# A recurrent layer with a gated FFN: two W2 pieces taken one by one, and the C matrices prepared before the W matrices

**Trace summary.** How to read it: one execution, slowest core, us unless ns; L and a number is a source line. 1 busy time by engine, 2 the same in 40 slices (tenths; PEclk the granted TensorE clock), 3 DMA queues, 4 the chain that set the end, 5 groups by cost and what they waited for, 6 DMA issues and landing times.

```text
span 3973.1 us, 62623 instructions; the slowest of 8 cores (3951.7 to 3973.1 us)
## 1 busy us (share of the span) xinstructions
PE 3080.3 (78%) x21760; PEld 2222.2 (56%) x21760; DVE 2196.7 (55%) x4122; ACT 1114.7 (28%) x2022; POOL 22.1 (1%) x46
## 2 busy tenths in 40 slices
PE   2401587988878887988888888988888788888887
PEld 1201266574747566574747566574747566564766
DVE  5680075564738466574738476564737475664401
ACT  3201322323323222323323222323223222323222
POOL 0010000000000000000000000000000000000000
PEclk9855698998989998998989999998989899999999
DMA  5776457574846667474847667574847657564866
GB/s 139 174 167 145 133 196 255 163 241 142 275 156 229 210 198 243 165 249 144 267 163 238 204 195 254 170 233 162 269 143 253 213 186 239 191 234 163 272 196 197
DMA packets 409237, 800.99 MB, mean 202 GB/s; under 512 B 50528, under 2 KB 50528, under 8 KB 406880
## 3 DMA queue, kind: packets, MB, share of 16 engines
q1 hardware_dynamic: 361184, 738.26, 57.0%
q10 hardware_dynamic: 41984, 41.95, 3.0%
q0 software_dynamic: 5760, 16.78, 2.8%
HBM read 755.01 MB, written 58.72 MB: 205 GB/s over the span
## 4 chain that ended last, share of the span: by engine, by line
PE 59%; DMA 31%; issue 3%; DVE 3%; ACT 3%; ACTq 0%; SPq 0%; DVEq 0%; POOL 0%; POOLq 0%
DMA wslot<-sc_w 17%; PE PB L786 15%; PE PB L564 12%; PE PA L847 7%; PE PB L696 6%; PE PB L847 6%; PE PA L696 5%; DMA wslot<-sc_b 4%; DMA wslot<-sc_c 3%; DMA h<-W 3%; PE PA L828 3%; PE PB L828 3%; DMA sc_w<-h 2%; DMA out<-xsl 2%; PE PB L426 2%
## 5 line engine op out<-in xcount | busy, mean ns | idle before, releaser
L786 PE MATMUL PB<-xnf,wslot 128*128 128x256 bf16 x8192 | 936.3, 278 | 72.4 <-DMA wslot<-sc_w 70.5
L786 PEld LDWEIGHTS PB<-xnf,wslot 128*128 128x128 bf16 x8192 | 815.4, 100 | 192.5 <-issue 81.1
L796 ACT ACTIVATE h<-PB,b_tab 128x256 bf16<-128x256 f32 x1024 | 485.8, 474 | 605.5 <-PE PB L786 569.8
L847 PE MATMUL PA<-h,wslot 128*128 128x256 bf16 x2048 | 289.6, 314 | 131.8 <-DMA wslot<-sc_w 131.8
L876 DVE SCALAR_TENSOR_TENSOR s_b<-xnf,d_tab,s_b 128x256 f32<-128x256 bf16 x256 | 124.0, 484 | 482.4 <-ACT g_b L860 461.9
L564 PE MATMUL PB<-xsre,wslot 128*128 128x512 bf16 x1024 | 268.7, 410 | 101.0 <-DMA wslot<-sc_c 78.1
L847 PEld LDWEIGHTS PA<-h,wslot 128*128 128x128 bf16 x2048 | 227.9, 112 | 193.5 <-issue 139.8
L696 PE MATMUL PB<-xnf,wslot 128*128 128x512 bf16 x1024 | 262.8, 422 | 79.9 <-DMA wslot<-sc_b 79.9
L426 PE MATMUL PB<-ident,s_b 128*128 128x128 f32 x256 | 62.1, 424 | 308.4 <-ACT s_b L418 214.4
L719 DVE TENSOR_TENSOR xsre<-vv,cS 128x512 bf16<-128x512 bf16 x128 | 88.6, 692 | 369.9 <-ACT vv L707 357.9
L828 PE MATMUL PA<-h,wslot 128*128 128x256 bf16 x2048 | 233.9, 272 | 45.2 <-ACT h L796 41.6
(11 more groups left out here) (93 smaller groups left out, 3063.4 us busy)
## 6 DMA issues: line engine op xcount, KB each, us to landing
wslot<-sc_w SPq DMA_DIRECT2D x256, 2048.0 KB, 12.1
wslot<-sc_b SPq DMA_DIRECT2D x32, 2048.0 KB, 17.7
wslot<-sc_c SPq DMA_DIRECT2D x32, 2048.0 KB, 10.7
xsl<-x SPq DMA_DIRECT2D x32, 1024.0 KB, 5.7
out<-xsl ACTq DMA_DIRECT2D x32, 1024.0 KB, 9.3
h<-W POOLq DMA_DIRECT2D x8, 1024.0 KB, 15.2
sc_w<-h SPq DMA_DIRECT2D x8, 1024.0 KB, 8.2
h<-W POOLq DMA_DIRECT2D x32, 256.0 KB, 4.4
```

The source lines that it names most:

```text
L786: inst = nc.tensor.matmul(bank[:, 0:256], pslot(jw)[:, kk * 1024 + ml * 128: kk * 1024 + (ml + 1) * 128], xnf_p[:, kk * NSUP + sub * NSUB: ...
L796: ev = S(lambda m2=mi, b=bank: nc.scalar.activation(h1[:, m2 * NSUB:(m2 + 1) * NSUB], b[:, 0:256], AF.Relu, bias=b1_tab[:, m2:m2 + 1]))
L847: inst = nc.tensor.matmul(w2bank[m], pslot(jw)[:, kl * 1024 + m * 128: kl * 1024 + (m + 1) * 128], h1[:, (q * 8 + kl) * NSUB: (q * 8 + kl ...
```

**Starting point.**

- time, median of 2 runs: 3971.13 us (3965.17 to 3977.08)
- profiled execution: its own time / span of its slowest core: 3974.19 us / 3973.1 us
- mean granted clock of TensorE on that core: 0.895
- busy: PE / DVE / ACT: 3080.3 us (78%) / 2196.7 us (55%) / 1114.7 us (28%)
- DMA: 800.99 MB, mean 202 GB/s
- chain that ended last, by engine: PE 59%, DMA 31%, issue 3%, DVE 3%, ACT 3%
- of it, loads of W pieces / B pieces / C pieces into slots: 17% / 4% / 3%

**Reference program.**

```python
xn = layernorm(x)                                   # x: 8 x 8192 x 1024, f32
# recurrent part
Lambda = exp(-exp(nu_log) + 1j*exp(theta_log))
Bu = einsum('ph,blh->blp', (B_re + 1j*B_im)*exp(gamma_log)[:, None], xn)
xs = scan(x_t = Lambda*x_{t-1} + Bu_t)              # complex, along the tokens
s  = einsum('hp,blp->blh', C_re + 1j*C_im, xs).real + D*xn
# FFN gate: 1024 -> 4096 -> 1024
g  = silu(relu(xn @ W1 + b1) @ W2 + b2)
return x + s*g
```

**Patch.** Two edits. In W2 the pieces q = 2 and q = 3 were waited for together and used together, bank by bank; now each piece is waited for, used for all eight banks, and given back by itself, and the Silu of a bank follows its matmuls of piece 3. At the start, the C matrices are prepared before W1 and W2, and the loads of C pieces are let go as soon as C is prepared; the loads of W pieces are let go after `w_prep`, as they were.

```diff
-                for q in range(2):
+                for q in range(4):
                     jw = w2p[sub][q]
                     pump()
                     piece_wait(jw)
                     inst = None
+                    gm = 0
                     for m in range(CH):
...
                                 start=(q == 0 and kl == 0),
-                                stop=False, skip_group_check=True)
-                    gm = TE.inc(inst)
-                    piece_done(jw, gm)
-                jw2, jw3 = w2p[sub][2], w2p[sub][3]
-                pump()
-                piece_wait(jw2)
-                piece_wait(jw3)
-                gm2 = 0
-                for m in range(CH):
-                    inst = None
-                    for q, jw in ((2, jw2), (3, jw3)):
-                        for kl in range(CH):
-                            inst = nc.tensor.matmul(
...
                                 stop=(q == 3 and kl == CH - 1),
                                 skip_group_check=True)
-                    gm2 = TE.inc(inst)
-                    SX(TE, gm2)
-                    new_gev[sub][m] = S(
...
-                piece_done(jw2, gm2)
-                piece_done(jw3, gm2)
+                        if q == 3:
+                            gm = TE.inc(inst)
+                            SX(TE, gm)
+                            new_gev[sub][m] = S(
...
+                    if q < 3:
+                        gm = TE.inc(inst)
+                    piece_done(jw, gm)
...
         if k == 0:
-            w_prep()
-            SX(WST[0])
-            SX(WST[1])
             bc_prep([(cre_d, sc_c[0], 1.0), (cim_d, sc_c[1], -1.0)],
                     h1, CI * NSUB)
-            for chx in BST + WST:
+            for chx in BST:
+                chx.wait(nc.sync)
+            pump_hold.discard("cre")
+            pump_hold.discard("cim")
+            pump()
+            w_prep()
+            for chx in WST:
                 chx.wait(nc.sync)
             pump_hold.clear()
             pump()
```

More of the change, by code:

```diff
@@ L834, in build_program @@
                                 start=(q == 0 and kl == 0),
-                                stop=False, skip_group_check=True)
-                    gm = TE.inc(inst)
-                    piece_done(jw, gm)
-                jw2, jw3 = w2p[sub][2], w2p[sub][3]
-                pump()
-                piece_wait(jw2)
-                piece_wait(jw3)
-                gm2 = 0
-                for m in range(CH):
-                    inst = None
-                    for q, jw in ((2, jw2), (3, jw3)):
-                        for kl in range(CH):
-                            inst = nc.tensor.matmul(
[L848 to L853, removed]
                                 stop=(q == 3 and kl == CH - 1),
                                 skip_group_check=True)
-                    gm2 = TE.inc(inst)
-                    SX(TE, gm2)
-                    new_gev[sub][m] = S(
[L859 to L862, removed]
-                piece_done(jw2, gm2)
-                piece_done(jw3, gm2)
+                        if q == 3:
+                            gm = TE.inc(inst)
+                            SX(TE, gm)
+                            new_gev[sub][m] = S(
+                                lambda bnk=w2bank[m], mm=m:
+                                nc.scalar.activation(
+                                    g_b[:, mm * NSUB:(mm + 1) * NSUB], bnk,
+                                    AF.Silu, bias=b2_tab[:, mm:mm + 1]))
+                    if q < 3:
+                        gm = TE.inc(inst)
+                    piece_done(jw, gm)
                 for jj, b in enumerate(ppb):
```

**Estimate beforehand.** The prediction took TensorE, where the change acts, to be bounded by weight pieces coming into three slots. Its terms, -132 - 55 - 40 + 12 = -215 us, gave 3756 us, taken as 3765 us for small returning waits, range 3700 to 3850 us.

**Effect.** The edit saved 6.6% of the run time.

| | before | after |
|---|---|---|
| time, median | 3975.1 us | 3714.31 us |
| ratio of the times | | 0.9345 (0.9334 to 0.9355) |
| profiled execution: its own time / span of its slowest core | 3974.19 / 3973.1 us | 3714.74 / 3713.7 us |
| mean granted clock on that core | 0.895 | 0.909 |
| DMA, mean | 202 GB/s | 216 GB/s |

The kernel became 6.5% faster, 261 us by the medians. The spans of the two profiled executions differ by 259.4 us. The start is compared first. From the trace after: a line of TensorE's timeline for C and one for B of step 1, then the chain that ended last, which answers to the earlier trace rows (start, length, what).

What follows compares the result with a forecast made beforehand.

Steps and rivals of the forecast that it cites:

- The wait for two pieces: In W2, TensorE's wait on the third piece for the fourth, 4.1 us per sub-step, goes: -132 us.
- The slow matmuls behind the wait: W2's PA half takes 289.6 us against 228.8 for PB; most of the 61 us is won back: -55 us.
- The wait for C: Earlier third slot starts the second sub-step's second C piece sooner; half of TensorE's 78.1 us wait counted: -40 us.
- The start: C prepared before W: second B piece lands at 511 us, where Bu of step 1 started at 499: +12 us.
- The strongest case against it, that transfers set the pace: Transfers, not slot release, set the pace; waits return at later pieces, start's 12 us remain: about 3990 us; within 2%: 0.09.

**Why the prediction was right, and which terms were off.**

The prediction was 3765 us (3700 to 3850); the kernel takes 3714.31 us. The main cause of the gain is that each of the last two W2 pieces (2 MB of weights each) is now a unit of its own, in two ways that count about the same: TensorE starts on the third piece while the fourth is landing, and the third slot is refilled while TensorE works on the fourth. With both the ratio is 0.9345. With the first alone (waits apart, slots given back together) it is 0.9635, with the second alone (slots apart, both waited for) 0.9681, both with the new start, which alone gave 1.0002. Worked out with the 3957.64 us of the chip they ran on, that is 259 us for both, 144 and 126 us for one: additive within the intervals of the ratios, which reach 12 to 14 us to either side for the two single ones.

- **The wait for two pieces, -132 us: right.** The forecast was that TensorE would no longer wait on the third W2 piece for the fourth. That wait was 131.8 us before and is 0 now. A piece keeps TensorE busy for 7 us and the wait was 4.1 us on average (7.5 at the longest), so the work on the third piece covers it.
- **The slow matmuls behind the wait, -55 us: right, some 11 us too small.** TensorE works 899.6 us on W2's matmuls instead of 965.5, 65.9 less. One half of the pair's matmuls had taken 61 us more than the other (289.6 against 228.8); all of that came back, and 5 us more, where 55 were counted. After a wait of 2.2 us the granted clock was 0.80 over the next 8.65 us in the sub-step read; in the changed kernel, without the wait, it is 1.00 throughout.
- **The wait for C, -40 us: mis-sized.** The third slot comes free earlier, and so the second C piece is loaded earlier. The step that failed was to count only half of the wait, because VectorE and ScalarE would end soon after. They did not stand in the way: the idle time before C fell from 78.4 to 0.7 us, outside the start. With the third slot given back late it was 78.5 us again.
- **W1, not in the sum.** Its wait fell from 72.4 to 48.5 us. With slots given back one by one the output store lands in 4.8 us (median) and not in 8.7 to 9.3, and a W1 load behind it in the queue is issued sooner. That is not the whole cause, for the wait also fell, to 41.5 us, with the slots given back together, where the store took 8.7 us. The waits that went are those for the fourth W1 piece of the second sub-step: 11 of them, 20.8 us in all, before; none in the changed kernel; one of 2.8 us with the slots given back together. There TensorE comes to that piece about 3 us later in each step, since the transposes ahead of it wait and take longer (150.0 us in all instead of 100.1), which is enough to cover a wait of 1.3 us per step on average. With TensorE made to wait for both pieces again the transposes take hardly longer than before (106.5 us) and the W1 wait is 37.8 us, so there the earlier store is enough. How the two share in the changed kernel no run shows.
- **The transposes, not in the sum, +39 us.** In the first sub-step TensorE now comes to the end of W2 before VectorE has done its scan, and ScalarE's Silu, which writes over the scan's scratch, waits for that. The transposes wait 23.4 us more, and take 16.1 us more (57.7 for 41.6 us), the granted clock being 0.67 in the one stretch of transposes that was read. With TensorE made to wait for both pieces again, these costs shrank to 64.3 and 42.2 us. So a part of the wait that went away had been hiding VectorE's scan; only the rest was gain. That is also the largest part of why making TensorE wait for both pieces cost 133 us and not the 182 us forecast from its rows.
- **The start, +12 us: right by the trace, not resolved by the times.** B of step 1 begins 11.5 us later in the changed kernel, as the sum of C and W in a row had it (its second piece was to land at 511 us and landed at 510.9). That it fits so closely is luck: C was done 13.6 us sooner than reckoned (270.8 for 284.4 us), and W's loads took some 10 us longer (227 for 217). The new start alone gave a ratio of 1.0002 (0.9982 to 1.0023).
- **The strongest case against it, that transfers set the pace, fell.** The same 800.99 MB go through at 216 GB/s instead of 202; before, in the sub-step read, the DMA had stood at 1 GB/s in the last 7 us of the work on the pair.

The terms now, read from the trace: -131.8 - 65.9 - 77.7 - 23.9 + 39.5 + 11.5 = -248.3 us of the 259.4 us between the spans. Smaller items (3.8 us of the B wait, 9.1 us of the matmuls of B and C) bring it to 261 us, 2 us from the spans. The forecast before rounding was -215 us. It was near partly by luck: what was too small or missing (C by 38 us, W1 by 24, the slow matmuls by 11, the smaller items by 13) was met in part by one term in the other direction that was missing too, the transposes with 39 us. Without those 39 us the time would have come to about 3675 us, an estimate from these terms, which is below the stated range.

The Trainium skill ("Perfetto Trace Analysis", section "Optimization Strategy") says that a gap that keeps repeating can mean too little SBUF for the next tile. Here the same three slots were enough: the two gaps closed when each slot was waited for and given back by itself.

**What to carry to other kernels.**

Where pieces go through a ring of slots, let each piece be waited for, used and given back by itself; taking two at a time costs twice, once in front (the first waits for the second) and once behind (the next load starts a piece later). Price a wait by its idle time plus the slow matmuls that the rows show behind it, and then ask which engine would have been waited for next: that one takes a part of the gain back. Moving work that is one long chain to another place at the start gains nothing if the piece that is needed last still comes last.

**What the runs showed of the hardware.**

Before the change TensorE waited 32 times on a W2 piece, 2.2 to 7.5 us each and 131.8 us in all. After the wait of 2.23 us that was read, the granted clock was 0.80 over the next 8.65 us (changed kernel: 1.00); after one of 2.5 us, where both pieces were waited for again, it was 0.67 over 5.15 us. Together with these waits went 66 us of matmul time. Not every such wait has this effect. In the changed kernel a wait of 2.89 us on a W1 piece was followed by 192 matmuls at full pace (0.110 us each), with a granted clock of 1.00:

```profile
1987.71 21.12 PE L786 MATMUL PB<-xnf,wslot 128*128 128x256 bf16 x192 [2.89 <-DMA wslot<-sc_w]
```

So the slow matmuls behind a wait have to be read from rows of that wait. The output store of 1 MB took 8.7 to 9.3 us (median) in the three kernels that give the third slot back together with the fourth, and 4.8 us in the three that give it back early. In the second half of W2 in the sub-step read of the changed kernel the DMA engines are 96% busy at 320 GB/s, so in that stretch there is little left to fill, while the mean over the span is 216 GB/s.
